# Routing tokens to expert slots in a decoder layer: a sort after the loop with one-hot matrices, or entries written per tile group by indirect DMA

## The chip, the cores and the metric

The kernel runs on one core of one Trainium2 chip. The time is device microseconds of one execution, as a median of several runs. A profiled execution of the same program gives the span, the rows and the chains below. Engines are called PE (matrix products), DVE (vector), ACT (scalar), POOL (GpSimd) and SP (the queue that issues most plain DMAs).

## What is computed

One decoder layer in float32 on 16 rows of 128 tokens with 512 channels: attention, a decaying scan over a context, and a mixture of 8 experts of which each token takes its best two. Only the last part is touched by the change:

```python
scores = jnp.einsum('btd,ed->bte', x, Wg)          # 8 experts
topk_s, topk_i = jax.lax.top_k(scores, 2)
probs = jax.nn.softmax(topk_s, axis=-1)
w = jnp.einsum('btk,btke->bte', probs, onehot(topk_i))
for e in range(8):
    h = silu(x @ W1[e].T) * (x @ W2[e].T)          # 352 hidden
    y = y + w[..., e:e + 1] * (h @ W3[e].T)
...
x = x + attention(layernorm(x))
x = x + scan(layernorm(x), ctx)
x = x + experts(layernorm(x))
```

## The kernel before, in words

A tile is 128 tokens; there are B = 16 tiles. Each engine runs its own program; they meet at semaphores. In the first part (`schedule`, about 21 iterations of some 20.6 us) the tiles go through a software pipeline: in iteration i an engine works on tile i - stage for each of its steps, in an order written out by hand in each engine's `body`. The steps that matter here are these. PE: `score`, `proj_q`, `turn_y`, `proj_o`, `turn_x3`, and `gate` (the expert scores of a tile, L539). DVE: `scan_max` (L909), `norm_x`, `split_x`, `numerator` (L951), the four `maxes` (L848), the rope products (L854, L862), `add_x2`, `stats_3`, `scan_q` (L930), `norm_3` (L835, writes x3n), `take_scores` (L972). POOL: `y_rows` (L248), `split_o` (L253), `add_ctx` (L259), and two rope sums (L264, L269). POOL's step for a tile stands in its list some two iterations ahead of DVE's step that feeds it, so `y_rows`, `split_o`, `add_ctx` and the first rope sum run back to back at the start of each of DVE's iterations.

Expert 0's weights are split in a high and a low part near the end of the loop: ACT makes the high part, `first_rest` on DVE the low part, four quarters of 128x1088.

After the loop DVE finds the two best experts of all tiles (`top`, L841 and L844), PE ranks every token within its expert by two products with a triangle and with ones (L569, L570), DVE turns ranks into rows and slots, builds one-hot matrices (`ones` L1103, `rows` L1110; `values` L238 on POOL and DVE), and PE multiplies them (L578), which yields token numbers and weights per slot (`ids_sb`, `w_sb`). Then DVE copies the first slot's token numbers to `idg` (L1136), and POOL gathers these tokens' rows from DRAM (`gather`, L293).

In the second part (`slots`) there are 37 slots of 128 tokens. Per slot: `gather`, four transposes, the two up products, silu, the down product, and `scatter` (L307), an indirect DMA that adds the weighted rows to the output. The weights of the next expert are split between slots (`split_next`, L204). Every engine reads what to do from the table `tab` with a register load (L187, L586).

SP starts with the constants, x and the weights, then zero rows (L348, L349), then per iteration the context loads and the stores of x2 and x3; after the loop it loads the experts one by one, each half waiting for the split of the expert before.

Of the kernel before, what the change touches and what calls it, by code (L numbers as in the profile page):

```python
# [7 lines left out]
U32 = mybir.dt.uint32  # L8
# [24 lines left out]
CONSTS = [("ident", P), ("cosq", HD), ("sinq", HD), ("cos", HD), ("sin", HD), ("iota", P), ("tri", P), ("ones", P), ("mask", P),  # L33
          ("thr", 15), ("tok", 32), ("spare", 1)]
# [9 lines left out]
def decoder(nc, x, ctxT, w_qkv, w_proj, ctx, wkv_wu, wgT, w_moe, consts, x3_dram, out):  # L44
    B = x.shape[0] // P
    with ExitStack() as stack:
# [36 lines left out]
        sc_all = sb("sc_all", [P, B, E])  # L83
        ids_sb = sb("ids_sb", [P, NS + 1], U32)
        w_sb = sb("w_sb", [P, NS])


        tab = sb("tab", [P, 2, NS], I32)
        nslot = sb("nslot", [P, 1], I32)
# [3 lines left out]
        phi = sb("phi", [P, 2 * B], F32R)  # L93
# [49 lines left out]
        gsb = kT[:, 0:FH]  # L143

# [5 lines left out]
        whi_ok x2_out spare_out x3T_ps x3T_ok sc_ps sc_ok top_ok oh_ok  # L150
        ds_ok e12_ok rk_ps one_ok rows_ok val_ok last_ok inv_ps tab_set step m_idg m_xg m_xT m_xhi m_xlo m_gu m_silu m_h m_hT
# [9 lines left out]
        groups = [(0, 1), (1, 4), (4, 10), (10, B)]  # L161
        block = stack.enter_context(nc.Block())
# [44 lines left out]
        CH = 8  # L207
        sort = wexp[:, 1].rearrange("p s n -> p (s n)")
        sel_p = sort[:, 0:2 * B * P].rearrange("p (a n) -> p a n", n=P)
        sel_v = sort[:, 2 * B * P:2 * B * (P + 3 * NS)].rearrange("p (a v n) -> p a v n", v=3, n=NS)  # L210
# [12 lines left out]

        top8, idx8 = tmp(B, 8), tmp(B, 8).bitcast(U32)
        ds12, e12 = tmp(B), tmp(B)
        idxf, oh = tmp(2, B), tmp(2, B, E)
        picked3 = tmp(B, E)
        picked = picked3.rearrange("p b e -> p (b e)")
        vals = tmp(2 * B, 3)
        divf, one_s = tmp(2 * B), tmp(2 * B, NS)  # L230

        NJ = 2 * B // CH

        def values(eng, j, done):

            at_j = slice(j * CH, (j + 1) * CH)
            eng.wait_ge(s["one_ok"], j + 1)
            eng.tensor_tensor(sel_v[:, at_j], one_s[:, at_j].rearrange("p a (o n) -> p a o n", o=1).broadcast_to([P, CH, 3, NS]),  # L238
                              vals[:, at_j].rearrange("p a (v o) -> p a v o", o=1).broadcast_to([P, CH, 3, NS]),
                              ALU.mult).then_inc(s[done], 1)  # L240

        @block.gpsimd
        def _(pool):
# [26 lines left out]

            nc.gpsimd.memset(omax[:], 0.0)
# [58 lines left out]
        def _(sp):  # L330
# [15 lines left out]
            x_group(3)  # L346
            sp.wait_ge(s["zero_ok"], 1)
# [39 lines left out]
            for e in range(1, E):  # L387
                load_expert(e)
# [4 lines left out]
        def _(pe):  # L393
# [32 lines left out]
            scored, gated = [], []  # L426
# [38 lines left out]
            def score(t):  # L465
# [4 lines left out]
                wait_prev(pe, s["sc_ok"], len(gated))  # L470
                for c in range(KD):
# [59 lines left out]

            def gate(e):
# [4 lines left out]
                wait_prev(pe, s["sc_ok"], len(gated))  # L537
                for k in range(KD):
# [29 lines left out]
            pe.wait_ge(s["oh_ok"], 3)  # L568
            pe.matmul(t0[:, 0:P], at["tri"], picked, start=True, stop=True)  # L569
            pe.matmul(t0[:, P:2 * P], at["ones"], picked, start=True, stop=True).then_inc(s["rk_ps"], 1)  # L570
            for a in range(2 * B):
                if a % CH == 0:
                    pe.wait_ge(s["rows_ok"], a // CH + 1)
                    if a // CH < NJ - 1:
                        pe.wait_ge(s["val_ok"], a // CH + 1)
                    else:
                        pe.wait_ge(s["last_ok"], 1)
                mm = pe.matmul(vp[:, 0:3 * NS], sel_p[:, a, :], sel_v[:, a].rearrange("p v n -> p (v n)"),  # L578
                               start=a == 0, stop=a == 2 * B - 1)
            mm.then_inc(s["inv_ps"], 1)  # L580
# [45 lines left out]
        def _(act):  # L626
# [119 lines left out]

            def first_expert(quarters):
# [6 lines left out]
            def body(i, at):  # L754
# [7 lines left out]
                at(5, rstd_3)  # L762
                at(2, lambda t: take_prob(t, 0))
# [25 lines left out]
            schedule(body, 5)  # L789

            act.wait_ge(s["ds_ok"], 1)
            nc.scalar.activation(e12, ds12, ACT.Exp).then_inc(s["e12_ok"], 1)
# [20 lines left out]
        def _(dve):  # L813
# [23 lines left out]
            def top(a, b):  # L837

                dve.wait_ge(s["sc_ok"], b)
                for tile in range(a, b):  # L840
                    v.max(top8[:, tile, :], sc_all[:, tile, :]).then_inc(s["top_ok"], 1)  # L841
                for tile in range(a, b):
                    dve.wait_ge(s["top_ok"], tile + 1)
                    v.max_index(idx8[:, tile, :], top8[:, tile, :], sc_all[:, tile, :]).then_inc(s["step"], 1)  # L844
# [52 lines left out]
            def tables():  # L897
# [4 lines left out]
                v.memset(ratio[:, :, 0:1], BIG)  # L902
                dve.wait_ge(s["tab_ok"], 1)
# [66 lines left out]
            def take_scores(e):  # L970
                dve.wait_ge(s["sc_ps"], e + 1)
                v.tensor_scalar(sc_all[:, e, :], att[:, 2, 0:E], 0.0, None, ALU.add).then_inc(s["sc_ok"], 1)  # L972

            def first_rest(quarters):

                for q in quarters:
                    dve.wait_ge(s["whi_ok"], q + 1)
                    v.tensor_tensor(wexp[:, 0, 1, q * WQ:(q + 1) * WQ], wraw[:, q * WQ:(q + 1) * WQ],
                                    wexp[:, 0, 0, q * WQ:(q + 1) * WQ].bitcast(F32), ALU.subtract).then_inc(wlo_ok[q % 2], 1)
# [12 lines left out]

            def body(i, at):
# [8 lines left out]
                at(5, numerator)  # L1002
                at(2, lambda t: maxes(t, 0))
                at(2, lambda t: maxes(t, 1))
                at(2, lambda t: maxes(t, 2))
                at(1, lambda t: rope_cos(t, 0, "q_ps", "ropeq_a"))
                at(5, add_x2)
                at(1, lambda t: rope_sin(t, 0, "ropeq_b"))
# [4 lines left out]
                at(5, norm_3)  # L1013
                at(1, lambda t: rope_sin(t, 1, "ropek_b"))
                at(3, add_x1)
                at(3, stats_2)
                at(4, weigh_ctx)
# [4 lines left out]
                if i == B + 3:  # L1022
                    first_rest((0, 1))
# [211 lines left out]
```

## Time and profile before

| | us |
|---|---|
| median of 3 runs | 708.13 (707.13 to 708.95) |
| the profiled execution, its time | 708.78 |
| the profiled execution, its span | 706.8 |
| PE busy | 604.8 |
| DVE busy | 452.8 |
| ACT busy | 364.5 |
| POOL busy | 261.8 |

The span runs from the first to the last instruction; the profiled execution's time is 1.98 us longer. Busy shares are averages over stages with different limits: the pipeline over tiles ends near 360 us, a stretch with little PE work lies between 360 and 440, and the slots take the rest. A row of the timeline gives the start, the duration, the engine, the line, the operation with output and inputs, and in brackets how long the engine was idle before and what ended that.

### The profile page before, as it was taken

To read this page: it belongs to the slowest core of one execution; us is meant where nothing else is said; L and a number is where in the kernel's file an instruction comes from. 1 tells how busy PE (TensorE), PEld (TensorE's weight loads), DVE (VectorE), ACT (ScalarE), POOL (GpSimd) and SP (SyncE) were. 2 spreads that over 40 slices of the span, in tenths; PEclk is the share of its full clock that TensorE was granted. 3 is DMA by queue.
4 is the path that set the end of the run, shared out by engine and by line. 5 is a ranking of instruction groups with operands and counts; after the bars stand their busy time and mean duration, and the time that the engine had idled before them with its cause. 6 is when DMAs were issued, how large, how long until landed. Compare 5 with 4: busy or idle time off the path is not lost.

```text
span 706.8 us, 15358 instructions
## 1 busy us (share of the span) xinstructions
PE 604.8 (86%) x4588; PEld 521.5 (74%) x4589; DVE 452.8 (64%) x895; ACT 364.5 (52%) x833; POOL 261.8 (37%) x255
## 2 busy tenths in 40 slices
PE   4679799999999999999864334999999999999981
PEld 3457578888878788888742333899999999999980
DVE  4564788889888888988877893435353554545330
ACT  4355577787887778888764201414242432424120
POOL 1221231233323123332221041456474855657521
PEclk9899899999999999999975555999999999999996
DMA  9600011110111111011411401456565757565442
GB/s 321 239 1 1 1 45 46 62 60 32 60 47 56 50 61 62 31 60 47 187 60 60 145 26 31 115 138 145 140 157 129 190 104 196 124 151 88 76 60 30
DMA packets 24398, 64.21 MB, mean 91 GB/s; under 512 B 2977, under 2 KB 2977, under 8 KB 22305
## 3 DMA queue, kind: packets, MB, share of 16 engines
q1 hardware_dynamic: 15984, 43.96, 18.0%
q0 software_dynamic: 8368, 19.67, 15.1%
q8 instruction: 26, 0.43, 0.3%
q14 instruction: 20, 0.16, 0.1%
HBM read 45.00 MB, written 18.61 MB: 90 GB/s over the span
## 4 chain that ended last, share of the span: by engine, by line
PE 77%; issue 9%; DVE 7%; DMA 3%; POOL 1%; ACT 1%; SPq 0%; POOLq 0%; DVEq 0%; ACTq 0%
PE qk_ps L396 11%; PE qk_ps L398 11%; PE qk_ps L397 10%; PE t L402 7%; PE vp L396 4%; PE vp L397 4%; PE vp L398 4%; PE att L482 4%; PE att L397 3%; PE att L398 3%; PE att L396 3%; PE att L487 3%; PE att L474 2%; PE qk_ps L402 2%; PE att L493 2%
## 5 line engine op out<-in xcount | busy, mean ns | idle before, releaser
L396 PE MATMUL qk_ps<-wbig,xnT_hi 128*128 (+1 forms) x424 | 156.1, 368 | 17.4 <-issue 14.3
L397 PE MATMUL qk_ps<-wbig,xnT_hi 128*128 (+1 forms) x424 | 148.7, 351 | 0.0
L398 PE MATMUL qk_ps<-wbig,xnT_lo 128*128 (+1 forms) x424 | 148.6, 350 | 0.0
L396 PEld LDWEIGHTS qk_ps<-wbig,xnT_hi 128*128 128x128 f32 x424 | 81.9, 193 | 24.7 <-issue 20.4
L398 PEld LDWEIGHTS qk_ps<-wbig,xnT_lo 128*128 128x128 f32 x424 | 81.7, 193 | 6.1
L248 POOL TENSOR_TENSOR yT<-num,rden 128x512 f32<-128x512 f32 x16 | 20.6, 1290 | 175.5 <-issue 143.2
L397 PEld LDWEIGHTS qk_ps<-wbig,xnT_hi 128*128 128x128 f32 x424 | 82.3, 194 | 4.3
L642 ACT ACTIVATE scratch<-att,nb 128x128 f32<-128x128 f32 x256 | 73.3, 392 | 1.9 <-DVE nb L848 1.7
L805 ACT ACTIVATE kT<-qk_ps 128x352 f32<-128x352 f32 x37 | 17.2, 465 | 102.2 <-PE qk_ps L398 102.2
L1170 DVE TENSOR_TENSOR qT<-qk_ps,kT 128x352 f32<-128x352 f32 x37 | 19.4, 525 | 75.9 <-ACT kT L805 75.9
L307 POOL DMA_INDIRECT y_out<-o_sb,ids_out x37 | 59.0, 1594 | 6.0 <-issue 5.7
L647 ACT ACTIVATE scratch<-att 128x512 f32<-128x512 f32 x64 | 38.1, 595 | 35.8 <-PE att L482 34.6
L300 POOL TENSOR_TENSOR holdp<-holdp 128x1 f32<-128x1 f32 x74 | 14.5, 196 | 104.0 <-PE t L402 89.5
L402 PE MATMUL t<-cst,xn 128*128 128x128 f32 x212 | 33.3, 282 | 16.9 <-DMA xn<-x3n_rows,idg 9.9
L799 ACT ACTIVATE oT_hi<-vp 128x384 fp32r<-128x384 f32 x37 | 18.2, 491 | 56.2 <-PE vp L595 56.2
L396 PE MATMUL att<-wbig,oT_hi 128*128 (+1 forms) x111 | 43.7, 394 | 2.0 <-DVE oT_lo L1164 2.0
L397 PE MATMUL att<-wbig,oT_hi 128*128 (+1 forms) x111 | 43.7, 394 | 0.0
L398 PE MATMUL att<-wbig,oT_lo 128*128 (+1 forms) x111 | 43.7, 393 | 0.0
L293 POOL DMA_INDIRECT xn<-x3n_rows,idg x38 | 38.1, 1003 | 14.0 <-DVE idg L1136 7.8
L848 DVE TENSOR_REDUCE nb<-att 128x4 f32<-128x512 f32 x64 | 40.6, 676 | 0.0
L264 POOL TENSOR_TENSOR wraw<-wraw 128x512 f32<-128x512 f32 x16 | 22.6, 1411 | 47.9 <-DVE wraw L862 46.5
L402 PEld LDWEIGHTS t<-cst,xn 128*128 128x128 f32 x212 | 25.8, 144 | 19.3 <-DMA xn<-x3n_rows,idg 10.5
(189 smaller groups left out, 1446.2 us busy)
## 6 DMA issues: line engine op xcount, KB each, us to landing
wraw<-w_moe SPq DMA_DIRECT2D x16, 1088.0 KB, 5.3
vT<-ctxT SPq DMA_DIRECT2D x16, 256.0 KB, 2.7
ctx_rows<-ctx SPq DMA_DIRECT2D x16, 256.0 KB, 2.9
y_out<-xres SPq DMA_DIRECT2D x16, 256.0 KB, 2.1
x3n_rows<-x3n SPq DMA_DIRECT2D x16, 256.0 KB, 2.0
xres<-x SPq DMA_DIRECT2D x2, 1536.0 KB, 13.8
scratch<-w_qkv SPq DMA_DIRECT2D x4, 512.0 KB, 7.2
scratch<-w_qkv SPq DMA_DIRECT2D x1, 1024.0 KB, 10.7
```

The source lines that it names most:

```text
L264: nc.gpsimd.tensor_tensor(qk[:, 0, :], qk[:, 0, :], rot[:, 0, :], ALU.add).then_inc(s["q_ok"], 1)
L293: nc.gpsimd.indirect_dma_start(xn[:], None, x3_dram, bass.IndirectOffsetOnAxis(ap=idg[:], axis=0)).then_inc(s["m_xg"], 16)
L307: nc.gpsimd.indirect_dma_start(out, bass.IndirectOffsetOnAxis(ap=ids_out[:], axis=0), o_sb[:], None, compute_op=ALU.add).then_inc(s["m_sc" ...
L396: pe.matmul(dst, hi[:, k, :], w_hi, start=first, stop=False)
L397: pe.matmul(dst, hi[:, k, :], w_lo, start=False, stop=False)
L398: return pe.matmul(dst, lo[:, k, :], w_hi, start=False, stop=last)
L402: mm = pe.transpose(dst[:, k * P:(k + 1) * P], src[:, k * P:(k + 1) * P], idm)
L482: mm = pe.transpose(att[:, r, c * P:(c + 1) * P], prob[:, KD * r + c, :], idm)
L487: mm = pe.matmul(att[HD * c:HD * c + HD, 0, r * P:(r + 1) * P], vh[:, HB * c + r, :], probT[:, KD * r + c, :], start=True, stop=True)
L642: a = nc.scalar.activation(prob[:, h, :], att[:, r, c * P:(c + 1) * P], ACT.Exp, bias=nb[:, h:h + 1])
L647: nc.scalar.activation(probT[:, KD * r:KD * r + KD, :].rearrange("p h n -> p (h n)"), att[:, r, :], ACT.Copy).then_inc(s["pt_ok"], 1)
L848: v.tensor_reduce(nb[:, KD * r:KD * r + KD], att[:, r, :].rearrange("p (c n) -> p c n", c=KD), AX_X, ALU.max, negate=True).then_inc(s["nb_ ...
```

## The change

Every group of tiles (`picks`: tiles 0-3, 4-7, 8-11, 12-13, 14, 15) is routed inside the loop. DVE takes the best experts of a tile one iteration after its scores (`top`, `find`) and, where a group ends, computes the one-hot choice (`experts_of`, `mark`, `pick`), a running count per expert (`count`) and the weights (`weights_1` to `weights_3`), with an exponential on ACT (`odds`). PE adds two small products per group in front of a gate (`rank`). In the next iteration DVE turns the rank into a row of a DRAM table (`take_rank`, `row_of`, `row_int`, `col_of`, `dest_of`), and POOL writes the entry of 8 bytes (token number, weight) of every token with two indirect DMAs per tile (`enter`), 32 in all: tiles 0 to 11 at hand-picked iterations around `y_rows`, tiles 12 to 15 after the loop. SP fills the table with spare entries at the start, and after the loop waits for all entries and loads the table (`tokens`, 128 rows of 1 KB). Each expert owns 16 columns of it; `cols` maps a slot to its column, and DVE loads column numbers into registers in the slots. Two quarters of the split of expert 0 move from DVE to POOL. The one sort with one-hot matrices goes away. The table of slots (`tab`) is computed as before, after the copy to `idg`.

```diff
+        picks = [(0, 4), (4, 8), (8, 12), (12, 14), (14, 15), (15, B)]
 # POOL
+            def enter(e):
+                g = pick_of[e]
+                if e == 0:
+                    pool.wait_ge(s["table_in"], 16)
+                pool.wait_ge(s["dest_ok"], g + 1)
+                pool.wait_ge(s["wt_ok"], 2 * g + 2)
+                for k in range(2):
+                    nc.gpsimd.indirect_dma_start(slots_dram, bass.IndirectOffsetOnAxis(ap=dest[:, 2 * e + k:2 * e + k + 1], axis=0),
+                                                 entry[:, e, k, :], None).then_inc(s["entry_out"], 16)
+            enter_first = {9: 0, 10: 2, 13: 4, 14: 6, 17: 8, 18: 10}
+            enter_second = {9: 1, 10: 3, 13: 5, 14: 7, 17: 9, 18: 11}
                 at(0, rope_k)
+                if i in enter_first:
+                    enter(enter_first[i])
                 at(3, y_rows)
+                if i in enter_second:
+                    enter(enter_second[i])
             schedule(body, 3)
-            for j in range(NJ - 1):
-                values(pool, j, "val_ok")
+            first_rest(pool, (1, 3))
+            for e in range(12, B):
+                enter(e)
 # SP
             x_group(3)
+            sp.dma_start(slots_dram, table).then_inc(s["table_in"], 16)
             sp.wait_ge(s["zero_ok"], 1)
...
-            for e in range(1, E):
+            load_expert(1)
+            sp.wait_ge(s["entry_out"], 32 * B)
+            sp.wait_ge(s["s_ps"], 4 * B)
+            sp.dma_start(tokens, slots_dram.rearrange("(p c) v -> p c v", p=P)).then_inc(s["tokens_in"], 16)
+            for e in range(2, E):
                 load_expert(e)
 # PE: score also waits for place_ok; gate calls rank of the group before
+            def rank(g):
+                pe.wait_ge(s["picked_ok"], g + 1)
+                pe.wait_ge(s["run_ok"], a + 1)
+                wait_prev(pe, s["place_ok"], g)
+                pe.matmul(att[:, 2, E:E + n * E], at["tri"], picked[:, 0:n, :]..., start=True, stop=False)
+                pe.matmul(att[:, 2, E:E + n * E], at["ones"], before[:, g % 2, 0:n, :]..., start=False, stop=True)
-            (L568 to L580: L569, L570, and 32 products L578)
+            rank(len(picks) - 1)
+            pe.matmul(vp[:, 0:E], at["ones"], before[:, len(picks) % 2, 0, :], start=True, stop=True)
 # DVE: order of the loop, new steps between the old ones
                 at(5, numerator)
+                at(6, top)
+                row_of(g - 1) where a group follows
                 at(2, lambda t: maxes(t, 0))
+                at(6, find); row_int
                 at(2, lambda t: maxes(t, 1))
+                experts_of where a group ends; col_of
                 at(2, lambda t: maxes(t, 2))
+                mark; dest_of
                 at(1, lambda t: rope_cos(t, 0, "q_ps", "ropeq_a"))
+                pick
                 at(5, add_x2)
+                count
                 rope_sin, stats_3, maxes 3, rope_cos, scan_q, norm_3
+                weights_1
                 rope_sin
+                weights_2
                 add_x1, stats_2
+                weights_3
                 weigh_ctx, denominator, norm_k, q_times_v, scan_p
                 if i == B + 3:
-                    first_rest((0, 1))
+                    first_rest(dve, (0,))
                 if i == B + 4:
-                    first_rest((2, 3))
-                    top(0, B - 1)
+                    first_rest(dve, (2,))
                 at(5, take_scores)
+                at(5, lambda e: take_rank(pick_of[e] - 1) if follows(e) else None)
 # DVE in the slots
+                    ahead = dve.value_load(cols[0:1, bass.ds(k + 2, 1)], ...)
+                    own_col = dve.value_load(cols[0:1, bass.ds(k - 2, 1)], ...)
-                    v.tensor_scalar(idg[:], ids_sb[:, bass.ds(k + 2, 1)], ...)
+                    v.tensor_scalar(idg[:], tokens[:, bass.ds(ahead, 1), 0], ...)
```

## Rows read from the trace of the kernel before

**Rows 1.** Busy time by stretch: us, then PE, PEld, DVE, ACT, POOL, granted clock, DMA.
```profile
200.00:300.00 100.00, 97.85 (x928) 80.45 (x926) 86.94 (x154) 79.73 (x206) 31.90 (x25) 1.00 0.14 49
500.00:600.00 100.00, 100.00 (x600) 93.70 (x599) 46.78 (x97) 34.36 (x57) 60.65 (x66) 1.00 0.62 145
```
**Rows 2.** Timeline: the last gate, the copy to idg, the first gather.
```profile
401.55 1.88 PE L539 MATMUL att<-wg_sb,scratch 128*128 128x8 f32 x8 [0.69 <-ACT scratch L738]
...
428.36 0.15 DVE L1136 COPY idg<-ids_sb 128x1 uint32<-128x1 uint32 x1
...
429.43 1.16 POOL L293 DMA_INDIRECT xn<-x3n_rows,idg  x1 [7.79 <-DVE idg L1136]
```
**Rows 3.** Timeline: a gate inside the loop on PE, two small steps on DVE.
```profile
258.50 0.96 PE L539 MATMUL att<-wg_sb,scratch 128*128 128x8 f32 x8
...
409.56 0.17 DVE L1080 TENSOR_SCALAR scratch<-scratch 128x8 f32<-128x8 f32 x1
409.77 0.17 DVE L1081 TENSOR_TENSOR_SCAN scratch<-cst,scratch 128x8 f32<-128x8 f32 x1
```
**Rows 4.** Instructions by source line: duration in ns min/median/max, first and last start.
```profile
L1103 DVE TENSOR_TENSOR scratch<-cst,scratch x4: 484/1288/2084, 413.2 to 419.9; 128x320 f32<-128x320 f32 x4
L835 DVE TENSOR_SCALAR xn<-xres,mv,rstd x16: 514/543/1487, 6.1 to 305.6; 128x512 f32<-128x512 f32 x16
```
**Rows 5.** Timeline of POOL beside two of these long instructions.
```profile
19.79 3.17 POOL L264 TENSOR_TENSOR wraw<-wraw 128x512 f32<-128x512 f32 x1 [17.13 <-DVE wraw L862]
...
418.88 2.72 POOL L238 TENSOR_TENSOR wbig<-scratch 128x960 fp32r<-128x960 f32 x1 [0.43 <-DVE scratch L1103]
```
**Rows 6.** Timeline of one iteration of the loop in full swing.
```profile
247.20 1.29 POOL L253 TENSOR_TENSOR oT_lo<-o_sb,oT_hi 128x512 fp32r<-128x512 f32 x1
247.79 0.69 DVE L854 TENSOR_TENSOR wraw<-qk_ps,cst 128x512 f32<-128x512 f32 x1 [0.18 <-PE qk_ps L398]
248.45 1.29 POOL L259 TENSOR_TENSOR xres<-xres,ctx_rows 128x512 f32<-128x512 f32 x1
251.25 0.40 PE L396 MATMUL vp<-wbig,oT_hi 128*128 128x512 f32 x1
251.45 0.69 DVE L854 TENSOR_TENSOR wraw<-qk_ps,cst 128x512 f32<-128x512 f32 x1 [0.32 <-PE qk_ps L398]
252.05 1.22 DVE L930 TENSOR_TENSOR_SCAN pq<-scratch 128x512 f32<-128x512 f32 x1
253.19 0.53 DVE L835 TENSOR_SCALAR x3n<-xres,mv,rstd 128x512 f32<-128x512 f32 x1
254.87 0.60 PE L402 MATMUL t<-cst,x3n 128*128 128x128 f32 x4
```
**Rows 7.** Groups of POOL by line: count, busy us, mean ns, idle before.
```profile
L307 POOL DMA_INDIRECT y_out<-o_sb,ids_out x37 | 59.0, 1594 | 6.0 <-issue 5.7
L293 POOL DMA_INDIRECT xn<-x3n_rows,idg x38 | 38.1, 1003 | 14.0 <-DVE idg L1136 7.8 <-issue 1.4
L204 POOL TENSOR_TENSOR wbig<-wraw,wbig 128x1088 f32 x14 | 37.4, 2672 | 2.4 <-issue 1.4 <-ACT wbig L201 1.0
```
**Rows 8.** DMA issues by line: count, KB each, median us from issue to landing.
```profile
vT<-ctxT SPq DMA_DIRECT2D x16, 256.0 KB, 2.7
xn<-x3n_rows,idg POOLq DMA_INDIRECT x38, 3.4
y_out<-o_sb,ids_out POOLq DMA_INDIRECT x37, 4.9
```
**Rows 9.** Timeline of the last tile: y_rows on POOL, norm_3 on DVE.
```profile
394.44 1.26 POOL L248 TENSOR_TENSOR yT<-num,rden 128x512 f32<-128x512 f32 x1 [9.29 <-DVE num L951]
...
399.14 0.55 DVE L835 TENSOR_SCALAR x3n<-xres,mv,rstd 128x512 f32<-128x512 f32 x1 [0.60 <-ACT rstd L733]
```
**Rows 10.** Register loads of DVE in the slots, by source line.
```profile
L187 DVEq TENSOR_LOAD <-tab x37: 301/305/336, 446.9 to 687.8; - x37
```
**Rows 11.** Timeline: the first instruction that waits for the zero rows.
```profile
45.06 0.69 DVE L880 TENSOR_TENSOR o_sb<-att,rinv 128x512 f32<-128x512 f32 x1 [4.61 <-ACT rinv L660]
```

More of the change, by code:

```diff
@@ L566, in _ @@
             schedule(body, 4)
[L568 to L580, printed above, removed]
+            rank(len(picks) - 1)
+            pe.wait_ge(s["run_ok"], B + 1)
+            pe.matmul(vp[:, 0:E], at["ones"], before[:, len(picks) % 2, 0, :], start=True, stop=True).then_inc(s["tot_ps"], 1)
             pe.wait_ge(s["tab_set"], 1)
@@ L835, in normalise, with top @@
                 return v.tensor_scalar(dst, src, mean, rstd, ALU.subtract, ALU.mult)
[L837 to L844, printed above, removed]
+            def top(e):
+                j = e - picks[pick_of[e]][0]
+                dve.wait_ge(s["sc_ok"], e + 1)
+                v.max(top8[:, j, :], sc4[:, j, :]).then_inc(s["top_ok"], 1)
@@ new lines, in pick, with count @@
+            def pick(g):
+                n = picks[g][1] - picks[g][0]
+                dve.wait_ge(s["oh_ok"], g + 1)
+                v.tensor_tensor(picked[:, 0:n, :], oh[:, 0:n, 0, :], oh[:, 0:n, 1, :], ALU.add).then_inc(s["picked_ok"], 1)
+            def count(g):
+                a, b = picks[g]
+                dve.wait_ge(s["picked_ok"], g + 1)
+                for e in range(a, b):
+                    dve.wait_ge(s["run_ok"], e + 1)
+                    later = before[:, g % 2, e - a + 1, :] if e + 1 < b else before[:, (g + 1) % 2, 0, :]
+                    v.scalar_tensor_tensor(out=later, in0=picked[:, e - a, :], scalar=float(P), in1=before[:, g % 2, e - a, :],
+                                           op0=ALU.mult, op1=ALU.add).then_inc(s["run_ok"], 1)
@@ L991, in start_up, with ends, follows @@
                 rope_sin(0, 1, "ropek_b")
+            def ends(e):
+                return e + 1 == picks[pick_of[e]][1]
+            def follows(e):
+                return e > 0 and e == picks[pick_of[e]][0]
             def body(i, at):
@@ L1002, in body @@
                 at(5, numerator)
+                at(6, top)
+                at(6, lambda e: row_of(pick_of[e] - 1) if follows(e) else None)
                 at(2, lambda t: maxes(t, 0))
+                at(6, find)
+                at(6, lambda e: row_int(pick_of[e] - 1) if follows(e) else None)
                 at(2, lambda t: maxes(t, 1))
+                at(6, lambda e: experts_of(pick_of[e]) if ends(e) else None)
+                at(6, lambda e: col_of(pick_of[e] - 1) if follows(e) else None)
                 at(2, lambda t: maxes(t, 2))
+                at(6, lambda e: mark(pick_of[e]) if ends(e) else None)
+                at(6, lambda e: dest_of(pick_of[e] - 1) if follows(e) else None)
                 at(1, lambda t: rope_cos(t, 0, "q_ps", "ropeq_a"))
+                at(6, lambda e: pick(pick_of[e]) if ends(e) else None)
                 at(5, add_x2)
+                at(6, lambda e: count(pick_of[e]) if ends(e) else None)
                 at(1, lambda t: rope_sin(t, 0, "ropeq_b"))
@@ L1077, in _ @@
-            then(v.tensor_tensor(cmp, cum[:, :, B - 1:B].broadcast_to([P, E, B - 1]),
-                                 at["thr"].rearrange("p (o n) -> p o n", o=1).broadcast_to([P, E, B - 1]), ALU.is_gt))
+            G = len(picks) - 1
+            row_of(G - 1)
+            top(B - 1)
+            row_int(G - 1)
+            find(B - 1)
+            col_of(G - 1)
+            experts_of(G)
+            dest_of(G - 1)
+            mark(G)
+            pick(G)
+            count(G)
+            weights_1(G)
@@ L1079, in _ @@
+            take_rank(G)
+            row_of(G)
+            weights_2(G)
+            row_int(G)
+            weights_3(G)
+            col_of(G)
+            dest_of(G)
+            cmp, cnt, last, room = tmp(E, B), tmp(E), tmp(E), tmp(E)
+            dve.wait_ge(s["tot_ps"], 1)
+            then(v.tensor_tensor(cmp, vp[:, 0:E].rearrange("p (e o) -> p e o", o=1).broadcast_to([P, E, B]),
+                                 at["thr"].rearrange("p (e n) -> p e n", e=E), ALU.is_gt))
             then(v.tensor_reduce(cnt, cmp, AX_X, ALU.add))
-            then(v.tensor_scalar(cnt, cnt, 1.0, None, ALU.add))
+            v.tensor_scalar(room, cnt, -1.0, float(B), ALU.mult, ALU.add)
```

255 lines of the change are left out of this document (136 added, 119 removed).

## The prediction, made before the changed kernel was run

> **What bounds the kernel now.** I read three views in this order. First the busy time by stretch: in the pipeline over tiles PE is busy 97.85 of 100 us and in the slots 100 of 100, both at a granted clock of 1.00, which is 2.4 GHz [rows 1]. In these two parts nothing but PE's own work or a wait put in front of PE can change the time. Second the timeline between them: the last gate ends at 401.55 + 1.88 = 403.43, and the first gather of the slots is issued at 429.43 [rows 2]. These 26.0 us are the sort; they are all on the path, and they are what the change can shorten. Third the timeline of one iteration of the loop [rows 6], because the change moves work from the gap into it: there the reader is to see how little room is left at each place where PE takes something from another engine. DVE has 13 idle us in 100, POOL 68, ACT 20 [rows 1].
>
> **The gap, before and after.** I count in the clock of the trace of before; what the loop loses comes on top, further down.
>
> The sort's work on DVE, POOL and PE goes. In its place stands a chain over two engines. DVE's steps on 8 to 64 columns cost 0.21 us when each waits for the one before (409.56 to 409.77 [rows 3]) and about 0.1 where they don't. Start with y_rows of the last tile, issued at 394.44 [rows 9]. Ahead of it the new steps of tiles 13 and 14 (two counts, three weights, a rank product) cost about 1.3, a scan_q held up behind a shifted add_ctx 0.8, and the quarter of the split that DVE loses gives 1.3 back: 0.8 later, so y_rows ends at 396.5.
>
> POOL then has two entries of tile 11, two quarters of the split, and eight entries of tiles 12 to 15. The trace has no plain indirect write. The gather's issue takes 1.00, the adding scatter's 1.59 [rows 7]; with 0.15 between instructions an entry is 1.15 to 1.75. I take 1.15, since like the gather it adds nothing. A quarter on POOL takes 2.67 [rows 7]. So the entries end at 398.8 and the first quarter at 401.45.
>
> Here a lock appears. L1103 takes 0.48 alone and 2.08 at most [rows 4]; the last one starts at 419.87 and ends at 421.95, which is 0.35 after the POOL instruction of two SBUF inputs that ran from 418.88 to 421.60 [rows 5]. One norm_x took 1.49 instead of 0.54 beside POOL's 19.79 to 22.96 [rows 4, 5], itself 3.17 instead of 1.3. So a DVE instruction with two SBUF inputs, or a tensor_scalar from SBUF to SBUF, waits until POOL's instruction ends, and the other way round. norm_3 of the last tile would start at about 400 and waits until 401.45: x3n is ready at 401.75, against 399.14 + 0.55 = 399.69 [rows 9]. POOL's second quarter follows to 404.4, DVE's own to 405.7. The Trainium skill (SBUF — State Buffer, Who interferes with whom) says the same of this pair and adds that copies and casts in a two-port mode take the lock too. By that rule row_int and col_of would also be held up inside the loop, an estimated 0.6 us more in all; the sum below leaves it out.
>
> With x3n at 401.75: transposes 1.1, ACT's copy 0.6, rank 0.95 (four matmul records at half the eight of a gate, 1.88 [rows 2]), gate 1.88, so scores at 406.4. From there to the last dest some fifteen dependent or half-dependent DVE steps (3.3), one rank on PE (0.95) and the hand-overs (0.5) make 4.8: 411.2. POOL meanwhile goes from 404.4 through 8 x 1.15 to 413.6; tile 15's entries could start at 411.3, so POOL sets the end, narrowly. Landing after the issue ends: 3.4 - 1.0 = 2.4 for the gather, 4.9 - 1.6 = 3.3 for the adding scatter [rows 7, 8]. I take 2.4: 416.0. The Trainium skill (DMA: Bandwidth & Descriptors, Specifications) says that transfers under 512 B make the engine read, modify and write. By that rule an entry of 8 bytes lands like the scatter and the sum is 0.9 worse; no row of before shows such a write.
>
> SP then loads the table: 2.7 for a load of twice the bytes [rows 8], 0.1 for the hand-over: 418.8. On SP, expert 1's load stands ahead (issued by about 405.7, so landed before) and experts 2 to 7 behind; these wait for splits in the slots anyway. Copy to idg and POOL's start: 429.43 - 428.36 = 1.07 [rows 2], so the first gather goes at 419.9. Gain: 9.5 us. With entries at 1.75 and landing at 3.3 the same sum gives 425.9 (POOL sets it by more, and y_rows is later): a gain of 3.5. After the gather all is as before; the tab steps hide behind the gather's landing of 3.4, as now.
>
> **What the loop pays.**
> 1. PE's ranks: two products, four records, half of a gate's 0.96 [rows 3]: 0.48, three times while PE is the bound: 1.4. No cover.
> 2. Iterations in which a group ends (three with PE full). DVE gets about 1.7 of small steps. x3n is done at 253.19 + 0.53 = 253.72 and PE takes it at 254.87 [rows 6]: 1.15 of room, and DVE's idle 0.18 and 0.32 [rows 6] on the way, 1.65 in all. Of the new steps 1.4 lie ahead of norm_3, which fits. But experts_of and mark (two SBUF inputs) fall on POOL's train of instructions at 247.20 and 248.45 [rows 6]. If POOL wins each race, the first waits until 248.45, the second until 249.75, the rope product moves from 247.79 to 250.05, and PE stalls 1.2 us; if DVE wins, 0.15. I take 0.9 each: 2.7.
> 3. The next iteration (row_of to dest_of) gets 0.5 and one lock: 0 to 0.5, I take 0.4 for two.
> 4. Four iterations with two entries between y_rows and split_o. split_o moves from 247.20 to 249.55 and ends at 250.85; proj_o takes it at 251.25 [rows 6], which fits. But add_ctx and the rope sum now run at 250.85 to 253.4, on top of scan_q (252.05 [rows 6]); whoever loses is 1.3 late, and PE loses about 0.25: 1.0 for four. At 1.75 per entry split_o ends at 252.0 and both locks fall worse: 0.75 to 1.5 each, 3 to 6.
> 5. Priced at nothing: top and find in each iteration (0.2, inside DVE's idle 13 of 100), odds on ACT (idle 20 of 100), entries ahead of y_rows (POOL idle 68 of 100 [rows 1]); if that cover were gone, each would be 0.2 to 2.3 per iteration. The table fill at the start stands on SP ahead of the zero rows, which are first awaited at 45.06 [rows 11], far behind it. In the slots DVE gets two register loads of 0.30 each [rows 10] per slot; 15 slots in 100 us make 9 us, against 53 idle [rows 1].
>
> Loop: 1.4 + 2.7 + 0.4 + 1.0 = 5.5. **Sum: 5.5 - 9.5 = -4.0 us.** The profiled execution takes 708.78 with a span of 706.8, so 704.8; it lies 0.65 above the median of 708.13, so the median forecast is 704.1, rounded 704.
>
> **The rivals.**
> A, slower: an entry costs POOL what the adding scatter does. Per entry price p the gap loses 8 to 10 times (p - 1.15) and the loop some 8 to 10 times the same, through split_o and the locks. From about 1.35 us per entry the gain is gone. At 1.75, with late landing: gap -3.5, loop 1.4 + 2.7 + 0.4 + 6.0 = 10.5, so +7.0: 715. For it: the scatter is the only indirect write to DRAM in the trace, and it is 0.6 dearer. Against: it also adds, and moves 2 KB per row.
> B, faster than forecast: DVE's small steps slip between POOL's instructions and the shifted train does not meet scan_q. The loop pays the ranks alone, 1.4, and norm_3 of the last tile starts ahead of POOL's quarter, 1.0 more in the gap: 1.4 - 10.5 = -9.1: 699.
> C, the gap merely changes owner: PE stalls in the loop fall on the worst side of each lock while an entry stays at 1.15. Loop 1.4 + 3.6 + 1.0 + 3.0 = 9.0, gap -9.5: 707.6, no difference that can be told.
> D, the fill of the table, 16384 rows of 8 bytes in DRAM, is moved piece by piece and the zero rows queue behind it beyond 45.06: tens of us slower. Both sides are contiguous, so this is unlikely.
>
> **How the numbers follow.** Chances: the forecast 0.40 (its own range 701 to 707), A 0.22, B 0.22, C 0.13, D 0.03. A measurement of this kernel can tell 0.3%, 2.1 us, from no change, so the border lies at 706.0 and 710.3. Faster: B and most of the forecast, 0.22 + 0.34 = 0.56. Same: the rest of the forecast, most of C and a little of A: 0.20. Slower: most of A, some of C, and D: 0.24. The range from 697 to 714 leaves out the far end of A, D and a little of B.
>
> **What would show it.** First gather about 4 us earlier than 429.43 in the new trace, with POOL busy without a pause from the last y_rows to the last entry; entries of 1.0 each; norm_3 of the last tile stretched beside POOL's quarter; in iterations where a group ends, experts_of or mark of a microsecond or more and a PE wait ahead of turn_x3; POOL's split_o 2.3 later after two entries. The slots take as long as before. Entries of 1.6, or PE waits for split_o, would make A; an iteration length unchanged where groups end would make B. Wrong altogether would be a first gather set by DVE's chain or by SP rather than by POOL.

## The result, and the profile after

The changed kernel takes 732.75 us (median of 4, 732.06 to 733.9), against 708.25 for the kernel before on the same chip: 1.0349 times as long, 95% interval 1.033 to 1.0368. The forecast was 704. The profiled execution has a span of 730.6 us, 23.8 more than before.

The first gather of the slots, 429.43 in before [rows 2], divides the span. In after it is issued at 426.79, 2.6 us earlier; from there to the end it takes 303.8 us instead of 277.4, 26.4 more. So the loop and the gap together gave back a little, as forecast, and the whole loss lies in the slots and behind them, where the forecast had put nothing.

Busy time by stretch in after, with the columns of [rows 1]:

```profile
200.00:300.00 100.00, 96.83 (x872) 78.83 (x870) 91.81 (x179) 79.11 (x205) 40.19 (x32) 1.00 0.15 50
500.00:600.00 100.00, 94.55 (x526) 86.15 (x525) 49.05 (x85) 32.31 (x53) 54.45 (x58) 0.95 0.58 127
```

The second line is the one to read: in the slots PE was busy 100 of 100 us at a granted clock of 1.00; now it stands for 5.45 us of 100, and the clock is 0.95. Over the 37 slots PE's transposes of h follow one another every 6.7 us in before; in after it is 6.7 as well, but for six pairs of slots of 8.6 to 8.7 each. That is 6 x 2 x 1.95 = 23 of the 26.4 us.

The timeline of after around one such pair (start, duration, engine, line, operation, then the idle time before it and its releaser):

```profile
552.99 0.49 PE L622 MATMUL vp<-cst,qT 128*128 128x128 f32 x3
...
555.90 0.56 DVE L1239 TENSOR_TENSOR oT_lo<-vp,oT_hi 128x384 fp32r<-128x384 f32 x1 [1.19 <-issue]
557.23 2.66 POOL L221 TENSOR_TENSOR wbig<-wraw,wbig 128x1088 f32 x1
557.36 3.69 DVE L221 TENSOR_TENSOR wbig<-wraw,wbig 128x1088 f32 x1 [0.90 <-ACT wbig L218]
...
560.98 0.51 DVE L1245 TENSOR_TENSOR qT<-qk_ps,kT 128x352 f32<-128x352 f32 x1
...
561.62 0.54 PE L622 MATMUL vp<-cst,qT 128*128 128x128 f32 x3 [1.79 <-DVE qT L1245]
570.31 0.49 PE L622 MATMUL vp<-cst,qT 128*128 128x128 f32 x3
```

Read it from the second row. DVE sits idle for 1.19 us in "issue" before L1239: its sequencer runs the two register loads. So DVE comes to its share of the split (L221) at 557.36, when POOL has started its own at 557.23. Both have two SBUF inputs. DVE's takes 3.69 us instead of 1.29, and ends at 561.05: it seems to get nothing done until POOL's ends at 559.89, since 559.89 + 1.29 is 561.18. The product of h (L1245) is queued behind it, and PE waits 1.79 us for that. The same place in before:

```profile
548.80 0.55 DVE L1164 TENSOR_TENSOR oT_lo<-vp,oT_hi 128x384 fp32r<-128x384 f32 x1
...
550.09 1.29 DVE L204 TENSOR_TENSOR wbig<-wraw,wbig 128x1088 f32 x1 [0.73 <-ACT wbig L201]
...
551.17 2.66 POOL L204 TENSOR_TENSOR wbig<-wraw,wbig 128x1088 f32 x1
552.22 0.53 DVE L1170 TENSOR_TENSOR qT<-qk_ps,kT 128x352 f32<-128x352 f32 x1 [0.84 <-ACT kT L805]
```

There DVE starts 1.08 us ahead of POOL, and so it is in all 14 half-splits of before (1.00 to 1.09). I call it a race which of the two shares starts first, and the time by which DVE is ahead its lead. By instruction (duration in ns min/median/max, first and last start), DVE's and POOL's shares in after:

```profile
L221 DVE TENSOR_TENSOR wbig<-wraw,wbig x14: 1291/1294/3690, 446.3 to 671.0; 128x1088 f32 x14
L221 POOL TENSOR_TENSOR wbig<-wraw,wbig x14: 2620/2719/3407, 447.4 to 672.0; 128x1088 f32 x14
```

DVE lost six of its 14 races by 0.13 to 0.28 us. The waits of PE in the slots of after (us in total, times, longest) count the same six:

```profile
PE vp L622 <- DVE qT L1245: 10.6, 6, 1.8
```

These 10.6 us are less than half of the 23. Most of the rest is the clock. Busy time of after by stretch, from where PE takes up work again at 561.62:

```profile
561.60:563.60 2.00, 1.91 (x9) 1.44 (x10) 1.81 (x5) 0.49 (x1) 0.36 (x2) 0.74 0.72 165
563.60:565.60 2.00, 2.00 (x8) 2.00 (x8) 0.39 (x1) 1.91 (x2) 1.81 (x3) 0.50 1.01 416
565.60:567.60 2.00, 2.00 (x13) 2.00 (x13) 0.90 (x1) 0.20 (x1) 2.00 (x2) 0.91 0.72 136
567.60:570.30 2.70, 2.70 (x14) 2.27 (x14) 1.24 (x3) 0.96 (x2) 1.40 (x1) 1.00 0.74 120
```

PE stood for 1.79 us, worked on at the lower of the two levels (0.50, 1.2 GHz, from 563.6 to 565.6), and was back at 1.00 by 567.6. Over these 6 us that is 2 x (0.26 + 0.50 + 0.09) = 1.7 us of full-speed work lost: as much again as the wait itself. It is the same in all six pairs: the granted clock of the second slot is 0.80 over its 8.63 to 8.71 us each time, which makes 10.3 us. So one lost race costs 1.8 + 1.7 and some, two slots of 8.65 instead of 6.66 being 4.0.

Another 1.3 us of the 26.4 lie behind all work. The last thing POOL does after the last scatter has landed is a DRAIN, first in before, then in after:

```profile
L46 POOLq DRAIN  x1: 6196/6196/6196, 700.3 to 700.3; - x1
```

```profile
L46 POOLq DRAIN  x1: 7502/7502/7502, 722.9 to 722.9; - x1
```

It is 7.50 in every version with the 32 entries below, and 6.20 in the versions of before. The forecast had nothing for it either. That the number of indirect DMAs sets it (75 in before, 107 in after) is not shown.

### The profile page after: what moved, and what is told of

It reads as the page before. It is cut to its first block, busy times and chain, and to the rows that moved or that the text cites. A ratio compares the mean times of both kernels' runs of the same rounds, so it can differ in the third digit from the quotient of the medians.

```text
span 730.6 us, 15764 instructions
## 1 busy us (share of the span) xinstructions
PE 616.1 (84%) x4578; PEld 526.0 (72%) x4579; DVE 480.2 (66%) x947; ACT 365.8 (50%) x838; POOL 296.1 (41%) x286
## 3 DMA queue, kind: packets, MB, share of 16 engines
q1 hardware_dynamic: 16160, 44.19, 17.6%
## 4 chain that ended last, share of the span: by engine, by line
PE 60%; issue 13%; DVE 12%; DMA 7%; POOL 2%; ACT 2%; POOLq 1%; SPq 0%; DVEq 0%; ACTq 0%
PE qk_ps L419 9%; PE qk_ps L420 8%; PE qk_ps L421 8%; PE t L425 6%; DMA y_out<-o_sb,ids_out 4%; PE att L506 3%; PE att L511 3%; PE vp L419 3%; PE vp L421 2%; PE vp L420 2%; DVE pq L1038 2%; PE att L420 2%; PE att L421 2%; PE att L419 2%; PE att L517 2%
## 5 line engine op out<-in xcount | busy, mean ns | idle before, releaser
L419 PE MATMUL qk_ps<-wbig,xnT_hi 128*128 (+1 forms) x424 | 160.6, 379 | 17.4 <-issue 14.3
L420 PE MATMUL qk_ps<-wbig,xnT_hi 128*128 (+1 forms) x424 | 152.0, 359 | 0.0
L421 PE MATMUL qk_ps<-wbig,xnT_lo 128*128 (+1 forms) x424 | 151.8, 358 | 0.0
L419 PEld LDWEIGHTS qk_ps<-wbig,xnT_hi 128*128 128x128 f32 x424 | 85.1, 201 | 27.0 <-issue 21.8
L421 PEld LDWEIGHTS qk_ps<-wbig,xnT_lo 128*128 128x128 f32 x424 | 84.4, 199 | 6.1
L420 PEld LDWEIGHTS qk_ps<-wbig,xnT_hi 128*128 128x128 f32 x424 | 85.6, 202 | 4.2
L1245 DVE TENSOR_TENSOR qT<-qk_ps,kT 128x352 f32<-128x352 f32 x37 | 19.3, 522 | 62.4 <-ACT kT L835 62.4
L221 DVE TENSOR_TENSOR wbig<-wraw,wbig 128x1088 f32 x14 | 32.1, 2292 | 19.2 <-ACT wbig L218 19.2
L1239 DVE TENSOR_TENSOR oT_lo<-vp,oT_hi 128x384 fp32r<-128x384 f32 x37 | 20.6, 557 | 34.5 <-issue 33.9
```

The source lines that it names most:

```text
L221: eng.tensor_tensor(lo, wraw[:, a:a + WQ], hi.bitcast(F32), ALU.subtract).then_inc(wlo_ok[q % 2], 1)
L419: pe.matmul(dst, hi[:, k, :], w_hi, start=first, stop=False)
L420: pe.matmul(dst, hi[:, k, :], w_lo, start=False, stop=False)
L421: return pe.matmul(dst, lo[:, k, :], w_hi, start=False, stop=last)
```

## The experiments

The theory after the comparison: the two register loads ahead of L1239 take away DVE's lead over POOL at the split, the races lost there cost the 26 us, and everything else of the change is a small gain. Its rivals: the loads cost by their number, so that one of them gives half the loss; or something else in the slots (the table's layout, the new indices) is the cause.

**1. The loads moved behind their first use.** In DVE's slot both loads go from the top to behind the split of the token rows, ahead of the copy to idg.

```diff
 def moe(k, X, M1, M2):
-    if X:  ahead = dve.value_load(cols[0:1, bass.ds(k + 2, 1)], ...)
-    if M2: own_col = dve.value_load(cols[0:1, bass.ds(k - 2, 1)], ...)
     if M2: ... oT_lo ...; split_next(nc.vector, k)
     if M1: ... hsb ...
     if X:  ... xnT_lo ...
+    if X:  ahead = ...
+    if M2: own_col = ...
```

> The changed kernel with DVE's two register loads of column numbers moved within each slot: from ahead of the low part of h (and so ahead of DVE's share of the next expert's split) to behind the low part of x. Theory T: the loads make DVE reach its split after POOL reaches its own, POOL's instruction of two SBUF inputs then holds DVE's back by 2.3 us in about 6 of 14 half splits, and PE waits. Then the slots return to the length of before (277.4 us from the first gather to the end, against 303.8), no split on DVE is longer than 1.3 us, and the median is about 706.4 (704 to 709). Rival R1: the 1.2 us of loads per slot lengthen DVE's own path wherever they stand: 725 to 733. Rival R2: the slots are slower because of the table in DRAM, the entries or the reads through a register column, not the loads: 728 to 733.

Measured: 710.96 us against 707.56, 1.0052 (1.0036 to 1.0069). The same two loads at another place of the same queue are worth 22 us. DVE's and POOL's shares:

```profile
L221 DVE TENSOR_TENSOR wbig<-wraw,wbig x14: 1291/1293/1330, 445.0 to 650.6; 128x1088 f32 x14
L221 POOL TENSOR_TENSOR wbig<-wraw,wbig x14: 2620/3104/3582, 446.1 to 651.0; 128x1088 f32 x14
```

No race is lost; by the records the lead is 0.08 to 1.07 us, and POOL's share grows to 3.58 at most. The time is 2 us above the 704 to 709 expected: the first gather is at 425.61, 3.8 before that of before, and the slots take 5.5 more. 3.3 of these lie between the first and the last transposes of h, in slots of up to 7.45. The other 2.2 lie behind the last one: 1.3 are POOL's DRAIN, most of the rest a longer wait of PE for the low part of h in the last slot (3.2 instead of 2.0).

The waits of POOL and of DVE in the slots (us in total, times, longest, from 450 to 690) point to where the 3.3 come from:

```profile
POOL holdp L318 <- DVE idg L1252: 61.5, 28, 3.3
...
DVE idg L1252 <- issue: 38.6, 27, 1.6
```

The loads now stand ahead of DVE's copy to idg, and the next gather needs that copy; in before POOL waited there for PE (34 times), not for idg. The gathers behind a split, which take 4.3 to 5.7 us to land, then land late: in seven slots PE starts its transposes within 0.13 us of the landing, where before had 0.26 at the least once the slots run full. These seven slots make 2.9 of the 3.3.

**2 and 3. The loads alone, in the kernel before.** Nothing of the change but two, or one, register loads from tab at the top of DVE's slot, whose values nobody uses; run 3 has the second of the two lines only.

```diff
 def moe(k, X, M1, M2):
+    if X:  dve.value_load(tab[0:1, 0, bass.ds(k, 1)], min_val=0, max_val=P - 1)
+    if M2: dve.value_load(tab[0:1, 0, bass.ds(k - 2, 1)], min_val=0, max_val=P - 1)
```

> The kernel before with two register loads added to DVE at the same place in each slot; what they load is not used. T: the same lock race as in the changed kernel, DVE's split 3.6 us long in about 6 of 14, median 732 (724 to 736). R1: about 720 to 733 with splits of 1.3 us throughout. R2: 708 to 710.

> The kernel before with one register load added at that place. In the kernel before DVE starts its split 1.0 to 1.1 us ahead of POOL, and one load is about 0.55 us. T: DVE is still first by 0.4 to 0.5, no split above 1.3 us, median 708 to 710. R1: half of the loss of two loads, 718 to 722. R2: 708.

Measured: with two loads 726.42 us, 1.0276 (1.0254 to 1.0299); with one 710.55, 1.0039 (1.0025 to 1.0053), just above what was expected. DVE's shares, first with two loads:

```profile
L204 DVE TENSOR_TENSOR wbig<-wraw,wbig x14: 1291/1293/3784, 447.4 to 665.4; 128x1088 f32 x14
```

then with one:

```profile
L204 DVE TENSOR_TENSOR wbig<-wraw,wbig x14: 1291/1293/1293, 448.2 to 652.7; 128x1088 f32 x14
```

So the loads make the loss in a kernel that has nothing else of the change, and not by their number: the second one costs 16 us, the first 3. With one load DVE's lead is 0.42 to 1.08 and no race is lost; with two, four are lost (3.38 to 3.78 us), and seven of the ten others are won by 0.24 or less. Four pairs of slots of about 17.6 instead of 13.3 are 17 of the 19 us that its slots lose. The rival that the loads cost by their number falls with that, and the one of another cause in the slots is left little room.

Run 3 loses no race and its slots are still 2.2 us longer than in before. Its two longest slots, 7.43 and 7.49, hold a wait of PE for gathered rows (timeline), and the gather in front of the second took 6.1 us to land (DMA issues of 562.0 to 563.4):

```profile
500.09 0.66 PE L402 MATMUL t<-cst,xn 128*128 128x128 f32 x4 [0.21 <-DMA xn<-x3n_rows,idg]
...
568.51 0.66 PE L402 MATMUL t<-cst,xn 128*128 128x128 f32 x4 [0.26 <-DMA xn<-x3n_rows,idg]
```

```profile
xn<-x3n_rows,idg POOLq DMA_INDIRECT x1, 6.1
```

That gather was issued at 562.36, 0.3 behind POOL's share, which took 3.24 beside DVE's. In before the slowest gather takes 5.4. In four slots of run 3 PE starts its transposes 0.04 us after the landing, and these four are 2.3 us longer than the rest.

**4. The collision taken away, the loads kept.** In after, POOL's share also waits for DVE's, so that the two never run together.

```diff
                         elif q % 2 == (eng is nc.gpsimd):
+                            if eng is nc.gpsimd:
+                                eng.wait_ge(wlo_ok[0], 2 * nxt + half + 1)
                             eng.wait_ge(s["whi_ok"], 4 * nxt + q + 1)
```

> The changed kernel with the loads where they were; POOL's share of each split waits for DVE's share to be done. T: DVE's split is 1.3 us again in all 14, and the slots return to within a few us of before: median 706 to 711 (POOL ends about 1 us later than in the kernel before). R1: the loads still stand on DVE's path: 725 to 733.

Measured: 719.42 us, 1.0169 (1.0152 to 1.0186); the expectation missed. DVE's shares take 1.29 each, and 12 us of the loss are gone, but the slots are still 14 us longer than in before. The waits of PE in the slots show the new place:

```profile
PE t L427 <- DMA xn<-x3n_rows,idg: 3.9, 6, 1.0
...
PE vp L624 <- DVE qT L1247: 1.1, 1, 1.1
```

POOL's share now begins when DVE's late one ends, and the next gather is queued behind it on POOL; PE waits for its rows (xn) six times. (The 1.1 of the last line is no loss: the last slot of before has the same.) Slots of 7.8 to 8.2 with one of 6.8 to 7.4 behind stand where the pairs of 8.6 stood. The wait takes the lost races away, and with them about half of the loss, but not the lateness, which has found another way to PE.

**5. The loads in time that DVE spends waiting.** In after, the load for the next index goes behind the split, ahead of the wait for silu; the load for the own row goes ahead of the wait for the last product.

```diff
     if M2: ... oT_lo ...; split_next(nc.vector, k)
+    if X:  ahead = ...
     if M1: dve.wait_ge(s["m_silu"], k) ...
...
     if M2:
+        own_col = ...
         dve.wait_ge(s["m_y"], ...) ...
```

> The changed kernel with each of DVE's two register loads where DVE waits anyway: the one for the gather ahead of the product of h (behind the split), the one for the scatter ahead of the wait for PE's down product. Refined theory: what counts is DVE's lead over POOL at the split; without loads in front of it the lead is 1.0 again, POOL's split takes 2.7 and not 3.1, and the slots take 277.5 to 279.5 us (282.9 with both loads behind x). Median 705 to 708. If the loads cost wherever they stand: 710 to 711 as with the loads behind x.

Measured: 706.83 us (10 runs) against 707.24, 0.9998 (0.9986 to 1.001). The two shares of the split:

```profile
L221 DVE TENSOR_TENSOR wbig<-wraw,wbig x14: 1291/1292/1294, 445.2 to 647.1; 128x1088 f32 x14
L221 POOL TENSOR_TENSOR wbig<-wraw,wbig x14: 2612/2688/2756, 446.3 to 648.1; 128x1088 f32 x14
```

The lead is 0.95 to 1.07 again, the slots take 278.2 (before: 277.4), and all of the 26 us is back. The same loads, in the same number, are free here: the 0.8 us more are less than POOL's longer DRAIN. This place restores the lead and also keeps the copy to idg free; the run does not tell the two apart. What is left of the change then comes out level by the median.

The three runs that follow take apart what the loop and the gap paid, each on top of the one before it.

**6. POOL's two quarters of the first split go to DVE, as before the change.**

```diff
-                    first_rest(dve, (0,))
+                    first_rest(dve, (0, 1))
...
-                    first_rest(dve, (2,))
+                    first_rest(dve, (2, 3))
...
-            first_rest(pool, (1, 3))
```

> As a3_loads_in_idle, and all four quarters of expert 0's split on DVE as in the kernel before. Theory: POOL's two quarters held the running count of the last tiles back for 5.6 us (a DVE instruction of two SBUF inputs on 8 columns) and delayed the last entries; without them norm_3 of tile 15 comes 4 us earlier though DVE has two quarters (2.5 us) more, and the first gather 4 to 5 us earlier: near 421.5 in the trace, median 701 to 704. Rival: DVE's chain to the last entry is the bound and takes the 2.5 us back: gather at 424 to 426, median as a3.

Measured: 702.4 us, 0.9932 (0.9915 to 0.9948). In after, on the way from the last y_rows to the first gather, stands this (timeline):

```profile
401.17 1.26 POOL L250 TENSOR_TENSOR yT<-num,rden 128x512 f32<-128x512 f32 x1 [5.41 <-issue]
...
404.24 5.57 DVE L904 SCALAR_TENSOR_TENSOR before<-picked,before 128x8 f32<-128x8 f32 x1
404.87 4.91 POOL L228 TENSOR_TENSOR wbig<-wraw,wbig 128x1088 fp32r<-128x1088 f32 x2
...
411.23 0.55 DVE L865 TENSOR_SCALAR x3n<-xres,mv,rstd 128x512 f32<-128x512 f32 x1 [0.60 <-ACT rstd L760]
```

A step on 8 columns, 0.17 us elsewhere, is held until both of POOL's quarters are done, 5.57 us, and norm_3 of the last tile is queued behind it. By the records it starts 0.63 before the first quarter, while POOL still issues an entry; in run 6, below, the same step beside an entry with another entry behind it is not held. Why the quarter came first is not shown. With the quarters on DVE:

```profile
401.48 1.26 POOL L250 TENSOR_TENSOR yT<-num,rden 128x512 f32<-128x512 f32 x1 [6.62 <-issue]
404.54 0.16 DVE L903 SCALAR_TENSOR_TENSOR before<-picked,before 128x8 f32<-128x8 f32 x1
406.17 0.55 DVE L864 TENSOR_SCALAR x3n<-xres,mv,rstd 128x512 f32<-128x512 f32 x1 [0.60 <-ACT rstd L759]
```

The 4.4 us between (410.59 in run 5 to 406.17) arrive in full at the first gather, 425.99 to 421.57.

**7. Both entries of an iteration ahead of y_rows on POOL.**

```diff
                 if i in enter_first:
                     enter(enter_first[i])
-                at(3, y_rows)
                 if i in enter_second:
                     enter(enter_second[i])
+                at(3, y_rows)
```

> As a4_split_on_dve, and both tiles' entries of an iteration ahead of y_rows, none between y_rows and split_o. Theory: the train of POOL's sums is no longer shifted onto scan_q. y_rows of tile 12 was 4.4 us later than in the kernel before; about 1.5 of it were the four iterations with entries behind y_rows: 2.5 to 3.5 now. First gather 1 to 2 us earlier than in a4, median 699.5 to 702. Rival: entries ahead of y_rows are held by DVE's tensor_scalar and delay y_rows itself: no gain, or a loss of 1 us.

Measured: 699.99 us, 0.9896 (0.9879 to 0.9913). y_rows of tile 12 comes 2.2 later than in before instead of 4.0, and the first gather 3.0 earlier than in run 6 (418.58). About 0.6 of both is no gain of the loop: tile 0 itself starts up to 0.7 earlier or later from one execution to the next. Counted from tile 0, tile 12 is 2.5 late instead of 3.7, as expected.

**8. DVE's group steps spread over the iteration.** In all iterations but the last ones, the steps that follow a group's end go one by one to places behind scan_q, norm_3, norm_k and the second rope product, and ACT's odds behind take_q, in place of ahead of the rope products. PE's rank waits for the group's whole count.

```diff
+                early = i < B + 2
...
-                at(6, lambda e: mark(pick_of[e]) if ends(e) else None)
-                at(6, lambda e: dest_of(pick_of[e] - 1) if follows(e) else None)
+                if not early:
+                    ends_now(mark)
+                    follows_now(dest_of)
...
+                if early:
+                    ends_now(mark)
+                    follows_now(col_of)
...
+                if early:
+                    ends_now(pick)
+                    follows_now(dest_of)
+                    ends_now(count)
...
```

> As a5_entries_ahead, and in the iterations up to 17 DVE's steps with two SBUF inputs, and its casts, moved from between the maxes to behind the second rope product, where POOL has no instruction. Theory: the two iterations in which a group ends lose 1.0 us each by the lock; y_rows of tile 12 is 1 to 2 us earlier than in a5 (shift 1.0 to 2.5 against before), median 698 to 700.5. Rival: the loss there was DVE's plain added time, not the lock: same as a5.

Measured: 695.89 us, 0.984 (0.9824 to 0.9856), better than expected. y_rows of tile 12 is 0.28 later than in before (0.36 counted from tile 0): of the loop's price next to nothing is left, the ranks on PE included. The rival, same as run 7, falls; but the steps left both POOL's train and the way to norm_3, and which of the two was worth more is not told apart. The first gather goes at 416.27, 13.2 before that of the kernel before, and the slots take 277.6. This version is the fastest one measured here, 11 us under before and 37 under after.

## Why the prediction was wrong

**The step that failed is the end of point 5 of the loop's price:** "In the slots DVE gets two register loads of 0.30 each [rows 10] per slot; 15 slots in 100 us make 9 us, against 53 idle [rows 1]." Two things in it are wrong. The size: a load is followed by register arithmetic, and the idle time in front of L1239 is 1.19 for the two, not 0.60. By source line in after:

```profile
L1234 DVEq TENSOR_LOAD <-cols x37: 299/312/321, 432.0 to 697.7; - x37
L1234 DVEq FUSED_REGOPS  x37: 183/190/197, 432.3 to 698.1; - x37
```

And, worse, the cover: 53 idle us of 100 is an average, while the loads stand at one place, ahead of the one DVE instruction of the slot that has to start before POOL's. The margin there was 1.0 us, and it was to be read in the timeline of before. The prediction had the lock in hand [rows 4, 5], priced it in the loop and in the gap, and did not ask about it where L204 stands on POOL for 2.67 us [rows 7] with a twin on DVE. By the rows the sum should have been: lead 1.0 less 1.2, so up to 14 races lost, each 2.67 less what room there is. None of the rivals had this either.

**The rest of the sum, piece by piece.** Forecast in the clock of before, with the loop's 5.5 put in; measured from the timeline of after:

| stretch | forecast | after |
|---|---|---|
| loop and first group steps: y_rows of the last tile later than 394.44 by | 0.8 + 5.5 = 6.3 | 6.7 |
| y_rows issued to x3n ready | 6.5 | 10.6 |
| x3n ready to the last dest | 9.4 | 8.1 |
| last dest to the end of the last entry's issue | 2.4 | 2.65 |
| to SP's load of the table | 2.5 | 1.2 |
| load to the copy to idg | 2.7 | 2.1 |
| copy to the first gather | 1.1 | 0.96 |
| first gather later than 429.43 by | -4.0 | -2.6 |
| gather to end of span | 0 | +26.4 |

- The loop's price was right in sum (0.7 of the 6.7 stand at tile 0 already). Each of the two iterations behind a group's end up to tile 9 put y_rows back 1.0 (forecast 0.9 and the rank on PE 0.48 apart), the iteration behind it 0.45 (forecast 0.2), and the iterations with an entry behind y_rows 0.22 to 0.27 each (forecast 0.25). Run 7 takes the last of these away and leaves the others; run 8 takes those too. So this was a matter of order, and the ranks, "No cover" in the forecast, cost next to nothing where the order is right.
- "norm_3 of the last tile would start at about 400 and waits until 401.45" was the right lock with the wrong victim. The running count (L904) met it first, and it was held until both quarters were done, not one: 4.1 more than forecast. Run 6 takes that out.
- The entries were near the value taken, 1.15: 0.96 to 0.99 of issue and 0.30 to the next, so 1.26 to 1.29. The queue of POOL, in after:

```profile
417.81 0.96 POOL L280 DMA_INDIRECT slot_rows<-cst,dest  x1 [2.28 <-DVE dest L949]
419.07 0.96 POOL L280 DMA_INDIRECT slot_rows<-cst,dest  x1 [0.30 <-issue]
...
421.60 0.96 POOL L280 DMA_INDIRECT slot_rows<-cst,dest  x1 [0.30 <-issue]
423.72 0.33 SPq L409 DMA_DIRECT2D kA<-slot_rows  x1
```

- "POOL sets the end, narrowly" fell in part: POOL waits 2.28 us for DVE's dest of tile 14, so DVE's chain sets the start of the last four entries, which the prediction had named as a sign that it was wrong. The four then run back to back on POOL; the last dest was ready 0.4 before POOL came to its first entry. In the sum it hardly tells. The landing and the table's load were each shorter than the rows of before allowed for (1.2 and 2.1 instead of 2.5 and 2.7).
- Rival A fell: an entry does not cost what the adding scatter does (0.97 against 1.59 of issue [rows 7]). Rival D fell: the first gather would not be early. B and C were about the loop, which lay between them. None of them could be seen in the total, which the slots decided. A's price was also summed 0.9 short: 425.9 leaves out the late landing that stands beside it, and the terms as given come to 426.8.
- The rule of the Trainium skill on copies and casts (SBUF — State Buffer, Who interferes with whom), which the sum had left out at 0.6 us, holds here. In the loop the cast (L937) and the one-input tensor_scalar (L942) of after were held as well:

```profile
L937 DVE CAST row_i<-row_f x6: 168/604/1156, 206.7 to 419.3; 128x8 int32<-128x8 f32 x3, 128x2 int32<-128x2 f32 x2, 128x4 int32<-128x4 f32 x1
L942 DVE TENSOR_SCALAR col_i<-row_i x6: 149/450/1198, 207.8 to 419.5; 128x8 int32<-128x8 int32 x3, 128x2 int32<-128x2 int32 x2, 128x4 int32<-128x4 int32 x1
```

 At 206.73 the cast ends 0.03 after POOL's y_rows, and col_i behind it 0.03 after split_o. The two were held 0.43 to 1.05 us each in the loop, about 4 us of DVE's time in all; how much of it reached PE, for which 0.6 had been estimated, was not measured apart. The Trainium skill's rule in the same section, that the engine that issues first takes the pair for its whole instruction, is what L221 shows at 557.23: 0.13 us late costs 2.4.
- The other rule of the Trainium skill that was weighed, that transfers under 512 B are read, modified and written (DMA: Bandwidth & Descriptors, Specifications), changed nothing that can be seen: the table's load was issued 1.2 after the last entry's issue, and a median entry of 8 bytes a row lands 2.8 after it was issued, against 3.4 for the gather [rows 8].

Still open: how much of the lateness of the gathers in run 3 is POOL's longer share, and how much their slower landing.

## What to carry to other kernels

Idle time of an engine covers a new instruction only where the instruction stands: for each added step, and a register load is one, look at the next instruction on that queue and at what it has to be ahead of. Where two engines take a lock in turn, the lead of the first is a resource with a size (here 1.0 us). Work put ahead of it costs little up to that size (3 us of 708 for one load) and the other's whole instruction beyond it. Put register loads behind the locked step, in front of a wait that ends late anyway, and not in front of what another engine needs next (run 1).

## What the runs showed of the hardware

- A register load on DVE's queue with its arithmetic takes 0.6 to 0.7 us (0.31 + 0.19 and the steps between). In after the two held back L1239 by about 1.2 us in 27 of the 37 slots, and by nothing behind each of the six lost races. There, as behind 557.36, DVE still had five issued instructions to work off; both loads ran beside them, and L1239 followed without a pause:

```profile
L1234 DVEq TENSOR_LOAD <-cols x1: 321/321/321, 561.4 to 561.4; - x1
...
L1236 DVEq TENSOR_LOAD <-cols x1: 308/308/308, 562.1 to 562.1; - x1
```

```profile
562.13 0.73 DVE L1257 TENSOR_SCALAR o_sb<-att,kA 128x512 f32<-128x512 f32 x1
562.85 0.56 DVE L1239 TENSOR_TENSOR oT_lo<-vp,oT_hi 128x384 fp32r<-128x384 f32 x1
```

- The lock does not look at size: 8 columns, 0.17 us of work, took 5.57 us until two instructions of POOL that came back to back were done; DVE did not get in between them.
- POOL's last DRAIN took 6.20 us in the versions of before and 7.50 in those with 32 more indirect DMAs.
- Each of the six waits of PE of 1.67 to 1.80 us in after was followed by a stretch at a granted clock of 0.50, which cost 1.7 us more. In run 4, where between the first and the last transposes of h PE waited 1.03 us at most, the clock stayed at 1.00 there.
- Some DVE work beside the issue of an entry stretches that issue. It took 1.40 to 1.54 us in four entries of after that norm_k runs into, and 1.34 to 1.37 in the four behind them, beside a scan (L1042), against 0.96 to 1.00. Beside norm_3 it did not (0.96 at 411.24). Which instructions do it, and why, is not shown. The first two:

```profile
217.52 1.54 POOL L280 DMA_INDIRECT slot_rows<-cst,dest  x1 [0.18 <-issue]
218.56 0.73 DVE L865 TENSOR_SCALAR kn<-xres,mv,rstd 128x512 f32<-128x512 f32 x1
219.36 1.37 POOL L280 DMA_INDIRECT slot_rows<-cst,dest  x1 [0.30 <-issue]
```
